# Layer 1 of a two-layer graph attention: small operations moved between VectorE, ScalarE and GpSimd, and two loads issued sooner

### What is the reference?

```python
def _layernorm(x, axis=-1, eps=1e-5):
    m = jnp.mean(x, axis=axis, keepdims=True)
    v = jnp.var(x, axis=axis, keepdims=True)
    return (x - m) / jnp.sqrt(v + eps)

# inputs: x (8, 2048, 128) f32, adj (8, 2048, 2048) int32
# layer 0: x = _layernorm(x + graph attention of x), as in the reference; not touched here
def _L1_gnn_ref(x, adj, in_proj_w, in_proj_b, out_w, out_b):
    E = 128
    H = 4
    D = E // H
    NEG = -1000000000.0
    B, N, _ = x.shape
    mask = jnp.where(adj[0] == 0, jnp.float32(NEG), jnp.float32(0.0))
    qkv = x @ in_proj_w.T + in_proj_b
    q, k, v = jnp.split(qkv, 3, axis=-1)
    def heads(t):
        return t.reshape(B, N, H, D).transpose(0, 2, 1, 3)
    q, k, v = (heads(q), heads(k), heads(v))
    scores = jnp.einsum('bhnd,bhmd->bhnm', q, k) / jnp.sqrt(jnp.float32(D))
    scores = scores + mask[None, None]
    attn = jax.nn.softmax(scores, axis=-1)
    out = jnp.einsum('bhnm,bhmd->bhnd', attn, v)
    out = out.transpose(0, 2, 1, 3).reshape(B, N, E)
    return out @ out_w.T + out_b

x = _layernorm(x + _L1_gnn_ref(x, adj, ...), axis=-1)
```

### What was edited?

In layer 1, the reciprocal of the row sums (now a power of -1), its widening, the addition of eps and the scaling of the norm run on GpSimd, in the order widening of tile i-1, norm of tile i-2, residual of tile i. The masked scores are written negated, and the second half's minimum starts from the first half's, which gives the negated maximum without an instruction of its own; the exponential takes a scale of -1. VectorE copies the turned reciprocals instead of ScalarE. The sync engine issues x1 ahead of the queries (and of the next graph's keys) and the mask ahead of the last head's queries and keys. A power of -1 needs one more constant in SBUF.

```diff
--- before.py
+++ after.py
@@ -80,7 +80,7 @@
     c = dict(
         ident=sb("ident", [P, P]), a=sb("a", [D, KINDS]), w_qkv=sb("w_qkv", [D, 3 * D]), w_out=sb("w_out", [D, D]),
         b_qk=sb("b_qk", [D, 2]), b_q=sb("b_q", [D, 1]), b_v=sb("b_v", [P, D]), b_out=sb("b_out", [P, D]),
-        half=sb("half", [P, 1]), masked0=sb("masked0", [P, 1]), high=sb("high", [P, 1]), ones=sb("ones", [P, 1]),
+        half=sb("half", [P, 1]), masked0=sb("masked0", [P, 1]), inverse=sb("inverse", [P, HEADS]), high=sb("high", [P, 1]), ones=sb("ones", [P, 1]),
         general=sb("general", [1, 1], I32),
     )
     loaded = hold.enter_context(nc.semaphore("loaded"))
@@ -106,6 +106,7 @@
             pool.memset(c["ident"][:], 0.0).then_inc(made, 1)
             pool.memset(c["half"][:], -0.5)
             pool.memset(c["masked0"][:], MASKED0)
+            pool.memset(c["inverse"][:], -1.0)
             pool.memset(c["high"][:], 0.0)
             pool.memset(c["ones"][:], 1.0)
             pool.wait_ge(made, 1)
@@ -1559,7 +1560,7 @@
         v = sb("v", [P, NT, D])
         mask = pair(sb, "mask", [P, N], BF16)
         t = sb("t", [P, HEADS, N])
-        part_max = sb("part_max", [P, HEADS, 2])
+        part_min = sb("part_min", [P, HEADS])
         neg_max = sb("neg_max", [P, HEADS])
         row_sum = pair(sb, "row_sum", [P, HEADS])
         pt = pair(sb, "pt", [P, HEADS, NT, P])
@@ -1585,7 +1586,7 @@
         keys_loaded = [sem(f"keys_loaded{h}") for h in range(HEADS)]
         v_loaded = [sem(f"v_loaded{g}") for g in range(GROUPS)]
         mask_loaded, x1_loaded, out_stored = pair(sem, "mask_loaded"), pair(sem, "x1_loaded"), pair(sem, "out_stored")
-        scored, part_done, neg_max_done, prob_done = (sem(s) for s in ("scored", "part_done", "neg_max_done", "prob_done"))
+        scored, part_done, prob_done = (sem(s) for s in ("scored", "part_done", "prob_done"))
         turned, pt_act, pt_dve, av_done = (sem(s) for s in ("turned", "pt_act", "pt_dve", "av_done"))
         inv_done, wide_done, wide_turned, inv_t_done, o_done = (sem(s) for s in (
             "inv_done", "wide_done", "wide_turned", "inv_t_done", "o_done"))
@@ -1662,14 +1663,14 @@
                     i = b * NT + nt
                     if not (static(i) and i < LAG):
                         store(i - LAG, (p - LAG) % 2)
+                    load_x1(i, p)
                     for h in range(HEADS):
+                        if h == HEADS - 1 and not (static(i) and i >= TILES - 2):
+                            load_mask(i + 2, p)
                         if not (static(i) and i == TILES - 1):
                             load_q(i + 1, h)
                         if load_after:
                             load_keys(b + 1, h)
-                    load_x1(i, p)
-                    if not (static(i) and i >= TILES - 2):
-                        load_mask(i + 2, p)
                     if first_of and not (static(b) and b == 0):
                         load_v(b)
 
@@ -1704,24 +1705,59 @@
 
             @block.gpsimd
             def _(pool):
+                spares = [pool.alloc_register(f"l1_spare{k}") for k in range(2)]
+
+                def ahead(*values):
+
+                    for spare, value in zip(spares, values):
+                        if not static(value):
+                            pool.reg_mov(spare, pool.to_reg(value))
+                    return [value if static(value) else spare for spare, value in zip(spares, values)]
+
                 def residual(i, p, n):
                     pool.wait_ge(x1_loaded[p], 16 * n)
                     if not (static(i) and i < 2):
                         pool.wait_ge(z_done, i - 1)
                     nc.gpsimd.tensor_tensor(res[p][:], x1[p][:], c["b_out"][:], ALU.add).then_inc(res_done, 1)
 
-                def root(i):
+                def widen(i, p):
+                    pool.wait_ge(prob_done, i * HEADS + HEADS)
+                    nc.gpsimd.tensor_tensor(inv_sum[:], row_sum[p][:], c["inverse"][:], ALU.pow).then_inc(inv_done, 1)
+                    inverted, read = ahead(i + 1, i)
+                    pool.wait_ge(c["made"], 2)
+                    pool.wait_ge(inv_done, inverted)
+                    if not (static(i) and i == 0):
+                        pool.wait_ge(wide_turned, read)
+                    nc.gpsimd.tensor_copy(inv_wide[:], inv_sum[:].unsqueeze(2).broadcast_to([P, HEADS, HD])).then_inc(wide_done, 1)
+
+                def norm(i, p, n):
+                    wait_apart(pool, c, mv_done, i + 1)
+                    nc.gpsimd.tensor_scalar(var_eps[:], mean_var[:, 1:2], EPS, None, ALU.add).then_inc(eps_done, 1)
                     pool.wait_ge(eps_done, i + 1)
                     nc.gpsimd.tensor_tensor(rstd[:], var_eps[:], c["half"][:], ALU.pow).then_inc(rstd_done, 1)
-
-                residual(0, 0, 1)
-                residual(1, 1, 1)
-                with pool.Fori(1, TILES // 2) as g:
+                    rooted, stored = ahead(i + 1, 16 * (n - 1))
+                    pool.wait_ge(c["made"], 2)
+                    pool.wait_ge(rstd_done, rooted)
+                    if not (static(i) and i < 2):
+                        pool.wait_ge(out_stored[p], stored)
+                    nc.gpsimd.tensor_scalar(normed[p][:], z[:], mean_var[:, 0:1], rstd[:], ALU.subtract,
+                                            ALU.mult).then_inc(normed_done, 1)
+
+                def step(i, p, n):
+                    if not (static(i) and i == 0):
+                        widen(i - 1, 1 - p)
+                    if not (static(i) and i < 2):
+                        norm(i - 2, p, n - 1)
+                    residual(i, p, n)
+
+                for i in range(4):
+                    step(i, i % 2, i // 2 + 1)
+                with pool.Fori(2, TILES // 2) as g:
                     for p in range(2):
-                        residual(g * 2 + p, p, g + 1)
-                        root(g * 2 + (p - 2))
-                root(TILES - 2)
-                root(TILES - 1)
+                        step(g * 2 + p, p, g + 1)
+                widen(TILES - 1, 1)
+                norm(TILES - 2, 0, TILES // 2)
+                norm(TILES - 1, 1, TILES // 2)
 
             @block.tensor
             def _(pe):
@@ -1823,10 +1859,10 @@
             @block.scalar
             def _(act):
                 def probabilities(i, p, h):
-                    act.wait_ge(neg_max_done, i * HEADS + (h + 1))
+                    act.wait_ge(part_done, i * (2 * HEADS) + (2 * h + 2))
                     if h == 0 and not (static(i) and i < 2):
                         act.wait_ge(inv_done, i - 1)
-                    nc.scalar.activation(t[:, h, :], t[:, h, :], ACT.Exp, bias=neg_max[:, h:h + 1],
+                    nc.scalar.activation(t[:, h, :], t[:, h, :], ACT.Exp, bias=neg_max[:, h:h + 1], scale=-1.0,
                                          accum_out=row_sum[p][:, h:h + 1]).then_inc(prob_done, 1)
 
                 def copy_blocks(i, p, h, g):
@@ -1834,17 +1870,9 @@
                     nc.scalar.activation(pt[p][:, h, g * BLOCKS:(g + 1) * BLOCKS, :].rearrange("p m n -> p (m n)"),
                                          blocks[:, (g % 2) * BANK:(g % 2 + 1) * BANK], ACT.Copy).then_inc(pt_act, 1)
 
-                def copy_inv(i):
-                    act.wait_ge(wide_turned, i + 1)
-                    if not (static(i) and i == 0):
-                        act.wait_ge(o_done, i)
-                    nc.scalar.activation(inv_t[:], misc[:, 0:P], ACT.Copy).then_inc(inv_t_done, 1)
-
                 def step(i, p):
                     for h in range(HEADS):
                         mine = [g for g in range(GROUPS) if COPIES[h][g] == "A"]
-                        if h == 1 and not (static(i) and i == 0):
-                            copy_inv(i - 1)
                         copy_blocks(i, p, h, mine[0])
                         if not (static(i) and i == TILES - 1 and h == HEADS - 1):
                             if h < HEADS - 1:
@@ -1862,7 +1890,6 @@
                         step(g * 2 + p, p)
                 step(TILES - 2, 0)
                 step(TILES - 1, 1)
-                copy_inv(TILES - 1)
 
             @block.vector
             def _(dve):
@@ -1873,20 +1900,25 @@
                     if half == 0 and not (static(i) and i == 0):
                         dve.wait_ge(turned, i * (HEADS * GROUPS) + ((h + 1) * GROUPS - HEADS * GROUPS))
                     wait_apart(dve, c, scored, i * (2 * HEADS) + (2 * h + half + 1))
+                    if half == 1:
+                        dve.wait_ge(part_done, i * (2 * HEADS) + (2 * h + 1))
                     cols = slice(half * HALF, (half + 1) * HALF)
                     nc.vector.tensor_tensor_reduce(
-                        out=t[:, h, cols], in0=scores[:, cols], in1=mask[p][:, cols], scale=1.0, scalar=-3.0e38,
-                        op0=ALU.add, op1=ALU.max, accum_out=part_max[:, h, half:half + 1]).then_inc(part_done, 1)
-
-                def negate(i, h):
```

(64 more changed lines are left out.)

### What did one profiled run look like?

How to read it: one execution, slowest core, us unless ns; L and a number is a source line. 1 busy time by engine, 2 the same in 40 slices (tenths; PEclk the granted TensorE clock), 3 DMA queues, 4 the chain that set the end, 5 groups by cost and what they waited for, 6 DMA issues and landing times.

```text
span 3330.6 us, 110099 instructions
## 1 busy us (share of the span) xinstructions
PE 3215.6 (97%) x35734; PEld 2748.8 (83%) x35734; DVE 2734.8 (82%) x6181; ACT 2707.9 (81%) x3852; POOL 671.9 (20%) x1547
## 2 busy tenths in 40 slices
PE   5999999999999969999999999999999999999999
PEld 4889999999999957887887887887887887887887
DVE  6877777777777748888888888888888888888887
ACT  4677777777777749998998998998998998998997
POOL 2544444444444420000000000000000000000000
PEclk8999999999999989999999999999999999999999
DMA  6988888888979752132123114114114114114111
GB/s 220 296 260 263 243 260 249 265 259 245 270 236 272 232 136 65 57 80 73 53 64 90 56 54 97 56 52 101 53 53 101 53 58 96 57 52 98 56 53 37
DMA packets 506579, 447.27 MB, mean 134 GB/s; under 512 B 52848, under 2 KB 462960, under 8 KB 490096
## 3 DMA queue, kind: packets, MB, share of 16 engines
q1 hardware_dynamic: 506480, 446.25, 46.3%
HBM read 325.72 MB, written 120.32 MB: 134 GB/s over the span
## 4 chain that ended last, share of the span: by engine, by line
PE 59%; issue 3%; DVE 0%; DMA 0%; ACT 0%; SPq 0%; POOL 0%; DVEq 0%; POOLq 0%
PE l_blocks_ L1753 28%; PE l_av_ L1769 15%; PE l_scores_ L1737 14%; PE l_misc_ L1784 2%; PE l_misc_ L1778 0%; DMA l_keys_<-kept_stacks 0%; ACT l_t_ L1829 0%; DVE l_pt_ L1888 0%; SPq L1622 0%; POOL l_rstd_ L1715 0%; DMA l_q_<-kept_stacks 0%; DVE l_t_ L1877 0%; ACT l_pt_ L1834 0%; DVE l_z_ L1910 0%; SPq L1629 0%
## 5 line engine op out<-in xcount | busy, mean ns | idle before, releaser
L1877 DVE CUSTOM_DVE_ANT_0 l_t_<-l_scores_,l_mask_ 128x1024 f32<-128x1024 f32 x1024 | 1222.1, 1214 | 39.4 <-DMA l_mask_<-kept_mask 18.2
L1753 PE MATMUL l_blocks_<-c_ident,l_t_ 128*128 128x128 f32 x8192 | 1177.6, 276 | 37.5 <-DVE l_pt_ L1888 33.7
L1753 PEld LDWEIGHTS l_blocks_<-c_ident,l_t_ 128*128 128x128 f32 x8192 | 923.2, 141 | 300.7 <-ACT l_pt_ L1834 177.0
L1834 ACT ACTIVATE l_pt_<-l_blocks_ 128x512 f32<-128x512 f32 x1536 | 855.3, 592 | 233.2 <-PE l_blocks_ L1753 233.1
L1829 ACT ACTIVATE l_t_<-l_t_,l_neg_max_ 128x2048 f32<-128x2048 f32 x512 | 1024.0, 2000 | 23.8 <-DVE l_neg_max_ L1883 23.8
L1737 PE MATMUL l_scores_<-l_keys_,l_q_ 96*128 96x512 f32 x2048 | 734.5, 440 | 21.8 <-DMA l_keys_<-kept_stacks 20.2
L1769 PE MATMUL l_av_<-l_pt_,l_v_ 128*32 128x128 f32 x16384 | 558.7, 278 | 0.0
L507 PE MATMUL l_av_<-l_xv_,l_pt_ 128*128 128x128 f32 x4096 | 521.6, 276 | 0.0
L1888 DVE COPY l_pt_<-l_blocks_ 128x512 f32<-128x512 f32 x512 | 354.3, 692 | 194.0 <-PE l_blocks_ L1753 192.9
L1769 PEld LDWEIGHTS l_av_<-l_pt_,l_v_ 128*32 128x32 f32 x16384 | 420.2, 110 | 87.2 <-issue 86.4
L507 PEld LDWEIGHTS l_av_<-l_xv_,l_pt_ 128*128 128x128 f32 x4096 | 489.3, 192 | 0.1
(11 more groups left out here) (79 smaller groups left out, 2233.8 us busy)
## 6 DMA issues: line engine op xcount, KB each, us to landing
l_adj_<-adj SPq DMA_DIRECT2D x128, 1024.0 KB, 6.1
l_mask_<-kept_mask SPq DMA_DIRECT2D x128, 512.0 KB, 3.5
kept_stacks<-l_qk_ SPq DMA_DIRECT2D x384, 128.0 KB, 3.7
kept_xt<-l_prep_ SPq DMA_DIRECT2D x127, 256.0 KB, 6.2
l_q_<-kept_stacks SPq DMA_DIRECT2D x1536, 16.0 KB, 1.6
l_keys_<-kept_stacks SPq DMA_DIRECT2D x96, 256.0 KB, 5.2
l_q_<-kept_xt SPq DMA_DIRECT2D x128, 128.0 KB, 2.2
kept_x1v<-l_x1v_ SPq DMA_DIRECT2D x128, 128.0 KB, 4.1
```

Source lines behind the costliest of these rows:

```text
L1753: last = nc.tensor.transpose(blocks[:, (g % 2) * BANK + k * P:(g % 2) * BANK + (k + 1) * P], t[:, h, m * P:(m + 1) * P], c["ident"][:])
L1834: nc.scalar.activation(pt[p][:, h, g * BLOCKS:(g + 1) * BLOCKS, :].rearrange("p m n -> p (m n)"), blocks[:, (g % 2) * BANK:(g % 2 + 1) * B ...
L1877: nc.vector.tensor_tensor_reduce(out=t[:, h, cols], in0=scores[:, cols], in1=mask[p][:, cols], scale=1.0, scalar=-3.0e38, op0=ALU.add, op1 ...
```

### What were the times without the change?

| | |
|---|---|
| median of 3 | 3333.23 us (3330.52 to 3336.53) |
| profiled execution | 3332.5 us, span 3330.6 us |
| busy, whole span | PE 97%, DVE 82%, ACT 81%, POOL 20% |
| layer 1 | about 1298 us to the end |
| busy in 1600 to 3300 us | PE 1670.2, DVE 1476.9, ACT 1507.8, POOL 105.2 of 1700 us |
| granted clock, 2008 to 2016, 2016 to 2024, 2024 to 2032, 2032 to 2040 us | 1.00, 0.89, 0.69, 1.00 |
| TensorE turns the widened reciprocals (L1778) | at 2001.85 us, then at 2024.05 us |
| GpSimd in layer 1, 128 times each | residual 459 ns (L1711), root 551 ns (L1715) |
| VectorE in layer 1, mean of one | masked half 1214 ns (L1877), negation 214 (L1883), norm 339 (L1935), reciprocal 168 (L1901), widening 227 (L1905), eps 149 (L1923) |
| ScalarE's copy of the reciprocals (L1841) | 284 ns |

### What did the forecast say?

The prediction took TensorE to bound layer 1, waiting only at seven changes of graph: 3333 less 55 us for those stalls, plus 4 us given back at the key loads and the end, gave 3282 us, range 3270 to 3305.

### What happened to the run time?

Run time went down by 0.58%.

The changed kernel takes 3314.03 us (3311.07 to 3317.58) against 3333.78 us, a ratio of 0.9942 with a 95% interval of 0.9924 to 0.9959: 20 us faster, where 51 us were forecast. The profiled execution has a span of 3308.9 us, 21.7 us less than before.

What follows compares the result with a forecast made beforehand.

Steps and rivals of the forecast that it cites:

- the 55 of the sum: At layer 1's changes of graph: seven TensorE stalls at 7.8 us each, 55 us, which the change would end whole.
- The granted clock near 0.7: After TensorE's 5.31 us idle at a change of graph: it then runs some microseconds at this lowered clock.
- what is given back: Mask load ahead of the last head's keys, landing near 2020.2: 0.5 us at each change of graph, 3 us.
- they bring nothing by themselves: Layer 1 tiles: roughly 1.5 us a tile leaving VectorE and 0.28 us leaving ScalarE give nothing, as TensorE never waits there.
- the root ahead of the residual: GpSimd at changes of graph: with norm off VectorE and x1 ahead of keys, this order ends the stall whole.
- 1 us on the end of the layer: GpSimd's eps, root and norm at the very end: about 1 us more.
- The way to the other side: GpSimd's chain to the widening taking 6.2 us: TensorE waits 1.7 us in 128 tiles, about 3500 us; chance of slower 0.06.

### Why the forecast had the way right and the size wrong

**What the change ended.** The prediction said that at each of seven changes of graph TensorE loses 7 to 9 us, since x1 was issued behind 3 MB of keys, GpSimd waited for x1 before the root, VectorE for the root, and TensorE for VectorE. That was right, in mechanism and size: 51 us were lost there before, against the 55 of the sum, and the 33.7 us of waits behind VectorE's block copy are gone after. The granted clock near 0.7 that it named is a mean over 8 us: in the kernel before it stood at 0.50 from 2024 to 2028 us and at 1.00 again from 2030. The line that did it is x1 ahead of the keys: the kernel before with that one line moved takes 3304.7 us against 3332.3, at least the gain of the whole change (3314.0 against 3333.8). The page "DMA: Bandwidth & Descriptors" of the Trainium skill, section "Queues, rings and completion order", says that on each DMA engine the descriptors of an issuing engine's row are taken in ring order. The trace agrees: x1 took 6.8 us to come (2014.11 to 2020.89) behind the keys, and 1.8 us (median of three) in the stretch of the kernel after that holds a change of graph.

**The step that failed: what is given back.** The prediction let the fourth head's keys land near 2020.2, just when they are due, and allowed 0.5 us at each change of graph, 3 us in all. It was 25 us. From the first keys' issue at 2002.36 in the kernel before, 2020.2 is 17.8 us; after the change the scores of the fourth head started 21.1 us after it (1998.20 to 2019.33). The 17.8 us are about what the keys took in the kernel before, without the mask ahead of the last of them: by the landings in the trace, over its seven changes of graph, the last keys came 17.2 to 18.3 us after the first keys' issue. Two things lengthened that. The 0.5 MB of mask ahead of the last head's keys made it 19.0 to 19.8 us where both loads were moved and the engines left as before. The moves between engines, which the prediction did not connect with the loads, made it, in a way told below, 18.9 to 19.7 us with x1 first and the mask last, and the whole change has 20.7 to 21.3 us. Nor did the prediction look at the three heads before the fourth, whose keys had come with next to nothing to spare and are now up to 0.4 us late each. That the keys are what is left is shown by loading only a quarter of them at each change of graph: the changed kernel then takes 3289.9 us, 24 us less, and the tiles there are as long as all others. The main cause of the result is thus one: the change turned a wait of TensorE for x1, through two engines, into a shorter wait for the keys themselves. Some 51 us were to be had at the changes of graph, and the stream of keys keeps 25.

**Moving the mask back does not help.** The prediction put the give-back down to the mask ahead of the last keys. With the mask moved behind them the waits for keys fell from 17.0 to 5.5 us, but 9.4 us of waits for the next tile's queries came in, and the kernel took 3317.1 us, no less than the 3314.0 of the whole change. With the engines as before the two places gave 3304.7 us (mask last) and 3304.0 (mask ahead). The queue is full for about a tile's time, and where the mask stands in it mostly picks who waits.

**The moves between engines.** The prediction said that they bring nothing by themselves, and that is so: an ordinary tile takes 15.81 us before and after, bound by TensorE, though VectorE's busy time falls from 2734.8 to 2635.7 us. They bring a little where VectorE was late: with a quarter of the keys, so that the loads hold nothing up, the seven graphs take 1775.1 us without the moves and 1770.3 with them. With both loads left in their old places the moved work makes the kernel slower, 3340.4 us against 3332.3, ratio 1.0020 (1.0010 to 1.0030): the same stall, now through GpSimd's widening. There the prediction was wrong in a part: it listed the root ahead of the residual among what ends the stall, and alone it ends nothing. It also put 1 us on the end of the layer; it was 2.3 us, a longer wait for the last widening (2.27 us against 0.76) and a norm behind GpSimd's 810 ns, and 4 us in three other traces with the moves (29.1 us from the last but one turning to the end, against 25.1).

**What the moves cost at the changes of graph.** With x1 first and the mask last in both, the kernel with the moves stands at 0.9953 of the kernel before and the one without at 0.9913. Of the 8.6 us between their traces 3.8 lie at the end and 4.9 at the changes of graph, where the keys come more slowly with the moves. Eight microseconds of the same change of graph, from 4 us after the first keys' issue, without the moves and with them (length, busy time and instructions of PE, PEld, DVE, ACT and POOL, granted clock, DMA share, GB/s):

```profile
2005.04:2013.04 8.00, 7.37 (x78) 5.92 (x74) 5.95 (x14) 6.61 (x10) 0.46 (x1) 1.00 1.21 214
2003.24:2011.24 8.00, 7.44 (x101) 6.02 (x94) 6.08 (x14) 6.66 (x11) 0.43 (x2) 1.00 1.24 195
```

Taken in this way at all seven changes of graph, the queue moved 210 to 223 GB/s in the three kernels without the moves that load all keys, and 193 to 199 in the three with them. The moved instructions need not run for that. At the start of layer 1, from 3 to 6 us after the first graph's first keys were issued, no engine works, and it is lower all the same (the kernel before, then the whole change):

```profile
1231.45:1234.45 3.00, 0.00 (x0) 0.00 (x0) 0.00 (x0) 0.00 (x0) 0.00 (x0) 0.50 1.03 228
1232.05:1235.05 3.00, 0.00 (x0) 0.00 (x0) 0.00 (x0) 0.00 (x0) 0.00 (x0) 0.50 1.12 217
```

Over all eight traces this stretch has 222 to 240 GB/s without the moves and 205 to 217 with them. What differs there is the program itself, and with it the new constant of four columns, which may move the buffers that the loads write in SBUF. No run changes that constant alone, so this cause stays open.

**The way to the other side.** The prediction gave a late widening in every tile, with about 3.3 us for GpSimd's chain against 4.5 us until it is needed, as the strongest way to a slower kernel. It did not come, but the margin was thinner than said: in an ordinary tile the chain took 4.0 us (2059.85, the moments, to 2063.89, the end of the widening), since the power of the four row sums takes 1.03 us and not 0.55, and the norm 0.81. The widened sums were turned at 2064.70, 0.8 us later, where the forecast left 1.2.

### What carries over to other kernels?

When a transfer of megabytes goes into a queue, look for the small load behind it that some in-order engine waits for, and issue that first; here this one line gave the whole gain. Then price the big transfer itself as the next limit: sum all bytes that the queue takes between its first issue and the last reader, at the rate of a loaded stretch, and compare the time with each reader's due time, not only the last one's. Work moved off an engine that the bottleneck does not wait for buys nothing in the steady part, and can cost at the end, where each link is bare. Compare the rate of the large loads before and after such a change, too; here it fell by a tenth, for a reason that stays open.

### What did the runs show of the hardware beyond what was expected?

GpSimd's groups in layer 1 after the change (line, operation, count, busy us and mean ns, idle before):

```profile
L1725 POOL TENSOR_TENSOR l_inv_sum_<-l_row_sum_,c_inverse 128x4 f32<-128x4 f32 x125 | 128.7, 1029 | 0.0
L1743 POOL TENSOR_SCALAR l_normed_<-l_z_,l_mean_var_,l_rstd_ 128x128 f32<-128x128 f32 x127 | 102.9, 810 | 21.8 <-POOL l_rstd_ L1737 21.4 <-issue 0.3
L1737 POOL TENSOR_TENSOR l_rstd_<-l_var_eps_,c_half 128x1 f32<-128x1 f32 x127 | 73.5, 579 | 10.6
...
L1731 POOL COPY l_inv_wide_<-l_inv_sum_ 128x128 f32<-128x128 f32 x125 | 36.2, 290 | 15.1
```

A power of four columns takes 1029 ns where one column takes 579, so about 150 ns a further column, an estimate from the difference of the two; VectorE's reciprocal of the same four took 168. The norm takes 810 ns on GpSimd and 339 on VectorE, while the widening copy takes 290 and 227. The "GPSIMD Engine Reference" of the Trainium skill, section 4.1, calls operations of one input roughly line-rate on GpSimd; the copy comes near that, the norm with two values a partition does not, and the measurement decides.

The masked half that starts from the other half's minimum takes longer, and the drain between the two shows as a wait of its own (page of the profile, after):

```profile
L1906 DVE CUSTOM_DVE_ANT_0 l_t_<-l_scores_,l_mask_,l_part_min_ 128x1024 f32<-128x1024 f32 x512 | 657.5, 1284 | 67.7 <-DVE l_part_min_ L1906 67.3
L1906 DVE CUSTOM_DVE_ANT_0 l_t_<-l_scores_,l_mask_ 128x1024 f32<-128x1024 f32 x512 | 619.6, 1210 | 40.5 <-PE l_scores_ L1773 21.6
```

That is 74 ns more in the operation and up to 0.17 us of waiting ahead of it, about 0.2 us together, against the 214 ns of the negation it replaces: as a saving for VectorE the chained minimum comes out even.
